# Graph attention: relu in the exponential ring, PSUM banks for side work, grouped outputs, half features

### What is the reference?

```python
def gat_layer(x, adj, W, a_self, a_neigh, b):
    feat = jnp.einsum('nf,hfo->hno', x, W)
    attn_self = jnp.einsum('hno,ho->hn', feat, a_self)
    attn_neigh = jnp.einsum('hno,ho->hn', feat, a_neigh)
    e = attn_self[:, :, None] + attn_neigh[:, None, :]
    e = jax.nn.leaky_relu(e, LRELU_ALPHA)
    e = e + MASK_VAL * (1.0 - adj)[None, :, :]
    alpha = jax.nn.softmax(e, axis=-1)
    out = jnp.einsum('hnm,hmo->hno', alpha, feat) + b[:, None, :]
    out = jnp.transpose(out, (1, 0, 2)).reshape(out.shape[1], -1)
    return jax.nn.elu(out)

def per_graph(x, a):
    h = gat_layer(x, a, W0, a_self0, a_neigh0, b0)
    return gat_layer(h, a, W1, a_self1, a_neigh1, b1)
...
x = x + _L0_xattn_ref(ctx_512, _layernorm(x, axis=-1), ...)
x = x + _L0_ffn_ref(_layernorm(x, axis=-1), ...)
x = x + _L1_xattn_ref(_layernorm(x, axis=-1), ctx_512, ...)
x = x + _L1_ffn_ref(_layernorm(x, axis=-1), ...)
```

### Which lines change?

The relu is written into the slot of the ring of exponentials (SBUF, now six slots) that the mask pass then reads and overwrites, and the two relu banks of PSUM become banks for side work alone; turned tiles keep two banks to themselves, with semaphores of their own. The outputs of a pair are made in one group of matmuls instead of four chunks two steps apart. Each feature matmul group is split into halves, one in its step and one in the next. The 16 mask steps of a later graph are spread over more steps, and several steps of a pair come earlier.

```diff
-        w0_turned, a_blocks = sb("g_w0_turned", [P, KD, F_IN]), sb("g_a_blocks", [P, KD, 2, 2 * GH])
+        a_blocks = sb("g_a_blocks", [P, KD, 2, 2 * GH])
...
+        w0_turned = low[:, :].rearrange("p (k f) -> p k f", k=KD)
...
-        NE = 5
+        NE = 6
...
-        relu_ps = [ps(f"g_relu_ps{i}", [P, N]) for i in range(2)]
+        side_ps = [ps(f"g_side_ps{i}", [P, N]) for i in range(2)]
...
-        MASK_AT = (None, 12, 98, 130)
-        LAG = NT
-        CHUNKS, ROWS, BACK = (9, 11, 13, 15), 14, 21
-        INVERSE, ROW_COPY, DIVIDE, LOW_EXP, ELU = 12, 17, 18, 19, 20
+        MASK_SPAN = (None, (12, 19), (97, 30), (129, 30))
+        LAG, SIDE_LAG = NT, 4
+        ATTEND, ROWS, BACK = 10, 12, 20
+        INVERSE, ROW_COPY, DIVIDE, LOW_EXP, ELU = 12, 15, 16, 17, 18
...
-                if step == 14:
+                if step == 11:
                     found.append(("self", segment + 1))
-                if step in (17, 20, 23, 26):
-                    found.append(("feature", segment + 1, (step - 17) // 3))
+                if step in (15, 18, 22, 25):
+                    found.append(("feature", segment + 1, (15, 18, 22, 25).index(step)))
...
-            order += ([("tile", i)] if i < TILES else []) + extras(i)
+            order += sides_at(i)
...
-                    pe.wait_ge(turn_free, freed_by[u - 1])
-                return turn_ps[u % 2]
+                    pe.wait_ge(side_free, freed_by[u - 1])
+                return side_ps[u % 2]
...
-            def feature(segment, t):
+            def feature(segment, t, half):
...
-                for c in range(chunks):
-                    last = pe.matmul(out[:, :], source(segment, c, t), weights[layer][:, c, :],
-                                     start=(c == 0), stop=(c == chunks - 1))
-                last.then_inc(turned, 1)
+                for c in range(half * 2, min(half * 2 + 2, chunks)):
+                    last = pe.matmul(side_ps[use_of["feature", segment, t] % 2][:, :], source(segment, c, t),
+                                     weights[layer][:, c, :], start=(c == 0), stop=(c == chunks - 1))
+                    if c == chunks - 1:
+                        last.then_inc(side_filled, 1)
...
             def turn(i):
-                out = begin(use_of["tile", i])
+                if i >= 2:
+                    pe.wait_ge(turn_free, i - 1)
                 pe.wait_ge(exp_done, i + 1)
...
-            def attend(pair, k):
+            def attend(pair):
                 segment, q = pair // GP, pair % GP
-                if k == 0:
-                    pe.wait_ge(turn_free, freed("tile", pair * PT + PT - 1))
-                    if pair >= 2:
-                        pe.wait_ge(divided, pair - 1)
-                for a in range(2):
+                pe.wait_ge(turn_free, pair * PT + PT)
+                if pair >= 2:
+                    pe.wait_ge(divided, pair - 1)
+                for k in range(NT):
+                    for a in range(2):
...
-                for k, at in enumerate(CHUNKS):
-                    if (i - at) % PT == 0 and 0 <= (i - at) // PT < PAIRS:
-                        attend((i - at) // PT, k)
-                for kind, *which in extras(i):
+                if (i - ATTEND) % PT == 0 and 0 <= (i - ATTEND) // PT < PAIRS:
+                    attend((i - ATTEND) // PT)
+                for kind, *which in sides_at(i - 1):
+                    if kind == "feature":
+                        feature(*which, 1)
+                for kind, *which in sides_at(i):
...
-                    if i >= 2:
-                        act.wait_ge(expo_ready, i - 1)
-                    act.activation(relu_ps[i % 2][:, :], neigh_ps[head % 2][:, :], ACT.Prelu,
+                    if i >= NE:
+                        act.wait_ge(turned, i - NE + 1)
+                    act.activation(expo[:, i % NE, :], neigh_ps[head % 2][:, :], ACT.Prelu,
...
-                    dve.tensor_tensor_reduce(expo[:, i % NE, :], relu_ps[i % 2][:, :],
+                    dve.tensor_tensor_reduce(expo[:, i % NE, :], expo[:, i % NE, :],
...
                 for graph in range(1, B):
-                    if 0 <= i - MASK_AT[graph] < len(masks[graph]):
-                        step, t = masks[graph][i - MASK_AT[graph]]
-                        step(t)
+                    for n, (step, t) in enumerate(masks[graph]):
+                        if i == MASK_SPAN[graph][0] + n * MASK_SPAN[graph][1] // len(masks[graph]):
+                            step(t)
```

More of the change, by code:

```diff
@@ L124, in gat_step @@
         turned, turn_free = sem("g_turned"), sem("g_turn_free")
+        side_filled, side_free = sem("g_side_filled"), sem("g_side_free")
         attn_done, rows_copied, divided = sem("g_attn_done"), sem("g_rows_copied"), sem("g_divided")
@@ L132, in gat_step, with sides_at @@
         MASK_STEPS = 4 * NT + 1
-        MASK_AT = (None, 12, 98, 130)
-        LAG = NT
-        CHUNKS, ROWS, BACK = (9, 11, 13, 15), 14, 21
-        INVERSE, ROW_COPY, DIVIDE, LOW_EXP, ELU = 12, 17, 18, 19, 20
+        MASK_SPAN = (None, (12, 19), (97, 30), (129, 30))
+        LAG, SIDE_LAG = NT, 4
+        ATTEND, ROWS, BACK = 10, 12, 20
+        INVERSE, ROW_COPY, DIVIDE, LOW_EXP, ELU = 12, 15, 16, 17, 18
         STEPS = TILES + BACK + LAG + 1
-        def extras(i):
+        def sides_at(i):
             segment, step = i // SEG, i % SEG
@@ L181, in load_context @@
                 if g >= 2:
-                    sp.wait_ge(turned, use_of["feature", SEGMENTS.index((0, g - 2)), NT - 1] + 1)
+                    sp.wait_ge(side_filled, use_of["feature", SEGMENTS.index((0, g - 2)), NT - 1] + 1)
                 sp.dma_start(ctx_t[:, g % 2, :], d["ctx_t"][g]).then_inc(ctx_loaded[g], 16)
@@ L186, in load_latent @@
                 if n:
-                    sp.wait_ge(turned, use_of["latent", n - 1] + 1)
+                    sp.wait_ge(side_filled, use_of["latent", n - 1] + 1)
                 heads = slice(n * LH, (n + 1) * LH)
@@ L192, in store_latent @@
             def store_latent(n):
-                sp.wait_ge(turn_free, freed("latent", n))
+                sp.wait_ge(side_free, freed("latent", n))
                 sp.dma_start(d["q_latent"][:, n * LH:(n + 1) * LH, :], q_latent[:, n % 2, :, :]
@@ L205, in _ @@
             load_context(2)
-            sp.wait_ge(turned, use_of["vector", 1] + 1)
+            sp.wait_ge(side_filled, use_of["vector", 1] + 1)
             butterflies.load(sp, 0)
@@ L224, in _ @@
                 if pair:
-                    pool.wait_ge(turned, use_of["rows", pair - 1] + 1)
+                    pool.wait_ge(side_filled, use_of["rows", pair - 1] + 1)
                 pool.tensor_copy(rsum_wide[:, :, :, :], rsums[:, pair % 2, :, :].unsqueeze(3).to_broadcast(
@@ L257, in self_terms @@
                 out = begin(use_of["self", segment])
-                pe.wait_ge(turn_free, freed("vector", layer))
+                pe.wait_ge(side_free, freed("vector", layer))
                 if layer == 0:
@@ L267, in self_terms @@
                                          vectors[layer][:, c, :], start=(c == 0), stop=(c == chunks - 1))
-                last.then_inc(turned, 1)
-            def feature(segment, t):
+                last.then_inc(side_filled, 1)
+            def feature(segment, t, half):
                 layer, graph = SEGMENTS[segment]
-                out = begin(use_of["feature", segment, t])
-                if t == 0:
-                    pe.wait_ge(w_loaded[layer], 16)
                 chunks = (1, KD)[layer]
-                for c in range(chunks):
-                    last = pe.matmul(out[:, :], source(segment, c, t), weights[layer][:, c, :],
-                                     start=(c == 0), stop=(c == chunks - 1))
-                last.then_inc(turned, 1)
+                if half == 0:
+                    begin(use_of["feature", segment, t])
+                    if t == 0:
+                        pe.wait_ge(w_loaded[layer], 16)
+                for c in range(half * 2, min(half * 2 + 2, chunks)):
+                    last = pe.matmul(side_ps[use_of["feature", segment, t] % 2][:, :], source(segment, c, t),
+                                     weights[layer][:, c, :], start=(c == 0), stop=(c == chunks - 1))
+                    if c == chunks - 1:
+                        last.then_inc(side_filled, 1)
             def neighbour(head):
@@ L283, in neighbour @@
                 if h == 0:
-                    pe.wait_ge(turn_free, freed("self", segment))
+                    pe.wait_ge(side_free, freed("self", segment))
                 if head >= 2:
@@ L299, in latent @@
                                          start=(c == 0), stop=(c == KC - 1))
-                last.then_inc(turned, 1)
+                last.then_inc(side_filled, 1)
             def turn(i):
-                out = begin(use_of["tile", i])
+                if i >= 2:
+                    pe.wait_ge(turn_free, i - 1)
                 pe.wait_ge(exp_done, i + 1)
                 for c in range(NT):
```

(53 more changed lines are left out.)

### What does the profiler show before the change?

One profiled execution on the slowest core, in us unless ns is written; L12 is line 12 of the kernel. 1 busy time (PEld: TensorE's weight loads), 2 busy tenths in 40 slices (PEclk: granted clock), 3 DMA queues, 4 the chain that ended last, 5 costly groups with the idle time before them and its releaser, 6 DMA issues. The chain is left out here.

```text
span 2232.8 us, 25642 instructions
## 1 busy us (share of the span) xinstructions
PE 1936.3 (87%) x9052; PEld 1401.2 (63%) x9052; DVE 1402.2 (63%) x2811; ACT 958.5 (43%) x2037; POOL 713.0 (32%) x486
## 2 busy tenths in 40 slices
PE   5798778988345955999999999999768999999998
PEld 4445444454134524788888888888636777777776
DVE  6966888668686152777777777777664334343434
ACT  4766677567211021655555555555341122121221
POOL 0111112112242021655555555555311222222222
PEclk7999999999777975999999999999989999999999
DMA  6001001010330094434443444444200000000002
GB/s 253 17 13 50 12 1 50 13 50 2 138 138 26 1 339 130 106 104 131 106 133 104 129 107 114 123 129 108 67 15 15 29 24 20 29 15 29 29 1 76
DMA packets 75310, 166.00 MB, mean 74 GB/s; under 512 B 7600, under 2 KB 40112, under 8 KB 67632
## 3 DMA queue, kind: packets, MB, share of 16 engines
q1 hardware_dynamic: 72432, 154.60, 23.3%
q10 hardware_dynamic: 2752, 9.77, 1.1%
HBM read 92.51 MB, written 21.50 MB: 51 GB/s over the span
## 5 line engine op out<-in xcount | busy, mean ns | idle before, releaser
L1191 POOL TENSOR_SCALAR x_expo<-x_expo,x_rsums 128x512 f32<-128x512 f32 x256 | 400.3, 1572 | 312.2 <-DVE x_rsums L1369 311.4
L1295 ACT ACTIVATE x_expo<-x_score_ps,x_neg_max 128x512 f32<-128x512 f32 x256 | 176.5, 689 | 208.1 <-DVE x_neg_max L1364 208.0
L399 ACT ACTIVATE g_expo<-g_expo,g_neg_max 128x512 f32<-128x512 f32 x256 | 184.0, 719 | 129.3 <-DVE g_neg_max L559 128.8
L1741 DVE SCALAR_TENSOR_TENSOR f_z<-f_up_ps,f_scale_now,f_silu 128x512 f32<-128x512 f32 x64 | 48.0, 750 | 302.8 <-PE f_up_ps L1590 294.4
L306 PEld LDWEIGHTS g_turn_ps<-ident,g_expo 128*128 128x128 f32 x1024 | 116.2, 147 | 184.6 <-DVE g_probs_t L498 137.5
L1539 POOL TENSOR_TENSOR f_z_low<-f_z,f_z_high 128x512 fp32r<-128x512 f32 x64 | 83.3, 1301 | 455.3 <-ACT f_z_high L1666 455.3
L306 PE MATMUL g_turn_ps<-ident,g_expo 128*128 128x128 f32 x1024 | 172.1, 295 | 62.1 <-DVE g_probs_t L498 56.8
L1388 DVE TENSOR_TENSOR x_probs_low<-x_turn_ps,x_probs_high 128x512 fp32r<-128x512 f32 x256 | 176.5, 690 | 68.7 <-ACT x_probs_high L1320 68.1
L1364 DVE TENSOR_REDUCE x_neg_max<-x_score_ps 128x1 f32<-128x512 f32 x256 | 169.9, 685 | 44.7 <-PE x_score_ps L1204 43.6
L1254 PE MATMUL x_out_ps<-x_o_now,x_latent_high 128*128 128x512 f32 x512 | 192.0, 416 | 4.5 <-DVE x_res L1402 2.3
L1748 DVE TENSOR_TENSOR x_res<-x_res,f_down_ps 128x512 f32<-128x512 f32 x256 | 172.0, 685 | 29.1 <-PE f_down_ps L1601 28.6
(11 more groups left out here) (201 smaller groups left out, 4142.3 us busy)
## 6 DMA issues: line engine op xcount, KB each, us to landing
x_o_now<-o_split SPq DMA_DIRECT2D x32, 1024.0 KB, 5.0
x_k_stack<-x_k_made SPq DMA_DIRECT2D x128, 256.0 KB, 4.6
x_q_stack<-x_q_made SPq DMA_DIRECT2D x128, 128.0 KB, 2.4
o_split<-x_o_made SPq DMA_DIRECT2D x8, 1024.0 KB, 14.3
f_raw<-in_up_gate SPq DMA_DIRECT2D x16, 512.0 KB, 3.7
x_res<-in_x SPq DMA_DIRECT2D x4, 1024.0 KB, 15.1
ffn_w<-in_ffn_w SPq DMA_DIRECT2D x1, 4096.0 KB, 22.3
g_room<-in_down_t SPq DMA_DIRECT2D x4, 1024.0 KB, 6.1
```

What stands on the lines that cost most here:

```text
L399: act.activation(expo[:, n % NE, :], expo[:, n % NE, :], ACT.Exp, bias=neg_max[:, n % 8:n % 8 + 1], scale=-1.0, accum_out=sums[:, n // PT ...
L1191: pool.tensor_scalar(expo[:, n % NE, :], expo[:, n % NE, :], rsums[:, n % 8:n % 8 + 1], None, ALU.mult).then_inc(probs_ready, 1)
L1295: act.activation(expo[:, n % NE, :], score_ps[n % 2][:, :], ACT.Exp, bias=neg_max[:, n % 8:n % 8 + 1], accum_out=sums[:, n % 8:n % 8 + 1]) ...
```

### What were the times without the change?

| what | us |
|---|---|
| median of 3 runs | 2240.31 (2233.64 to 2244.01) |
| the profiled execution's own time | 2234.61 |
| its span in the profile | 2232.8 |
| PE busy | 1936.3 (87%) |
| DVE busy | 1402.2 (63%) |
| ACT busy | 958.5 (43%) |

### Faster or slower?

Slower: a run takes 4.0% more time than it did.

The kernel takes 2329.05 us (2324.68 to 2332.30, 4 runs) against 2240.72 us before: the ratio is 1.0397, 95% interval [1.0367, 1.0428]. It is slower by 88 us. The loss lies in the graph attention: in the two profiled executions, whose spans differ by 97.7 us (2330.5 against 2232.8), the first DVE instructions of the next stage, at 594.47 us of the span before, start 97.0 us later.

What follows compares the result with a forecast made beforehand. The prediction took neither engine as filling the stage: PE and DVE wait for each other in a ping-pong. Terms -30 - 12 - 10 + 30 = -22 us gave 2218 us, range 2186 to 2248 us.

Steps and rivals of the forecast that it cites:

- Work hardly changes; order does.: Graph attention, PE and DVE ping-pong: the change reorders work with hardly any added; perfect overlap worth about 64 us in all.
- The earlier outputs take away 30 us of DVE's wait before the division.: Graph attention: outputs made six steps before the division instead of three, so DVE's 30 us of waiting there should go.
- The group starves DVE for up to 2 us in 16 pairs, 30 us.: Pairs beside layer-1 features: PE's 4.5 us output group outlasts DVE's 3 us of turned tiles, about 30 us back.
- Half features count nothing.: Feature matmuls in halves end no earlier and DVE copies them as many steps behind as before: 0 us counted.
- Separate banks and spread masks win some 22 us.: Spread masks win 12 us over three mask-making stretches; separate side banks free some 10 of PE's 52 us turning wait.
- The strongest way to the other side: The output group starves DVE in all 32 pairs, 64 us against 52 saved: about 2252 us; slower had chance 0.18.

### Why was the prediction wrong?

The forecast was a gain of 22 us, to 2218 us; the kernel lost 88 us.

The main cause is where the change puts the elu of a pair relative to PE's group of outputs. The kernel after with the elu alone moved from step 18 back to step 20 took 2236.7 us instead of 2329.05: that one number is worth 92 us, more than the whole loss. The mechanism follows from the order of the programs. On PE the group of outputs of the next pair stands behind the turn of tile 18. That turn needs the bank that DVE empties with its copy of tile 16, in DVE's step 20. An elu in step 20 comes after that copy and the mask pass behind it, and runs beside the group. An elu in step 18 comes ahead of the copy. In the pair looked at, its 1.1 us and a mask pass of 2.46 us behind it hold up the copies that PE waits for; when PE has them and makes the group in 4.84 us, DVE has no more than two copies and two mask passes left and then idles 3.84 us. Over the whole stage PE's idle time before turning was 170 us (62 us in the kernel before), and 107 us with the late elu; DVE's wait for turned tiles was 78 us (1 us before), and 6 us with the late elu. DVE's waits for turned tiles and for features together fell by 95 us, about the whole gain of 92. The early elu was tried only with the outputs in one group, so the 92 us are the price of the two together.

Each step of the prediction, then:

- **"Work hardly changes; order does."** This failed. The relu moved from PSUM to SBUF, so the mask pass reads two SBUF operands, and it is then held up by POOL's butterflies: 220.4 us of mask passes against 174.2. Moving the relu alone in the kernel before cost 40 us; cutting the butterflies in the kernel after gave 48 us back, and brought the pass from a mean of 861 ns to 687. These blocked passes had no term in the sum. The Trainium skill has it ("SBUF — State Buffer", section "Who interferes with whom"): a DVE instruction with two SBUF inputs contends with a GpSimd instruction that reads SBUF, since its second input comes through a read interface that the two share. The trace agrees: 2.46 us beside a butterfly, 0.68 us elsewhere.
- **The earlier outputs take away 30 us of DVE's wait before the division.** The wait did go, from 30.2 us to nothing. But the step counted the earlier pair steps as a gain alone; that they also move DVE's elu out from beside PE's group was not looked at, and it cost 92 us, three times the 30. The other early steps are a gain, though a smaller one: with all steps of a pair late the kernel took 2252.4 us, with only the elu late 2236.7.
- **The group starves DVE for up to 2 us in 16 pairs, 30 us.** A mechanism that is there, put down to the wrong thing. The waits were 78 us. Yet with the group whole and the steps of a pair as before, the kernel took 2252.4 us, and 2249.7 us in chunks: in this kernel the group costs some 3 us as long as DVE has its elu to do beside it. In the kernel before, where side work shares the two banks, the group alone did cost 36 us; what makes that difference, the banks or another part of the change, was not tried.
- **Half features count nothing.** In the kernel after DVE's wait for features rose from 37 to 74 us; with the late elu it was 51 us, so part of the rise belongs to the same cause. The split itself was not tried alone.
- **Separate banks and spread masks win some 22 us.** There is a gain: with chunks, old steps and the butterflies cut the kernel took 2201.4 us, 39 under the kernel before. Its parts were not told apart, and the wait that the banks were to shorten did not shrink: PE's wait for DVE before turning was 72.5 us in that kernel, against 52.1 before.
- **The strongest way to the other side** named the group in all 32 pairs, at 2252 us. It had the side and the two engines right, but only 12 us of the loss of 88, and put them down to the group alone: it left out the blocked passes and the place of the elu.

The two causes add up almost without touching each other. Cutting the butterflies gave 48 us back in the kernel after, and 48 us in the kernel with chunks and old steps. The group and the early steps together cost 79 us with whole butterflies (2249.7 to 2329.05) and 80 us with cut ones (2201.4 to 2281.3). So the early steps do not need the long mask pass to be dear: with the butterflies cut DVE still waited 62 us for turned tiles. How an elu of 1.1 us then comes to some 2.5 us a pair (an estimate: 80 us over 32 pairs) stays open. In one sum: 2201 for the kernel with chunks, old steps and cut butterflies, +48 for the blocked passes, +3 for the group, +77 for the earlier steps makes 2329.

### What carries over to other kernels?

Where two engines run in program order and hand tiles over through two buffers, a long block of work on one can be hidden beside a long block of the other, and makes both engines wait if they lie one behind the other: here two steps of an elu of 1.1 us were worth 92 us. Before moving either by a step, follow which instruction of the one stands behind which of the other, and keep the two blocks in the same place. Before moving an operand from PSUM to SBUF, look at which engines work on SBUF meanwhile: the profile here shows such a block as longer busy time of the instruction held up, not as a wait, so compare the longest duration of a group with its median (here 2465 against 682 ns), not its mean alone.

### What did the runs show of the hardware?

The mask pass costs the same whether it reads its first operand from PSUM or from SBUF, as long as POOL is quiet: a median of 680 ns before and of 682 ns after. Beside a butterfly of 2.35 us it took up to 2465 ns, and with the first operand in PSUM never more than 693 ns. The same pass before and after (number of passes, then shortest, median and longest in ns, first and last start in us):

```profile
L559 DVE CUSTOM_DVE_ANT_0 g_expo<-g_relu_ps,g_mask x256: 673/680/693, 23.6 to 570.9; 128x512 f32<-128x512 f32 x128
L565 DVE CUSTOM_DVE_ANT_0 g_expo<-g_expo,g_mask x256: 673/682/2465, 23.7 to 670.0; 128x512 f32<-128x512 f32 x128
```

A wait of PE can cost more than its own time. In the kernel after, PE idled 1.62 us before one turn and 1.87 us before the next, made the four transposes of each in 1.12 us (0.66 us elsewhere) and the group behind them in 4.84 us; the first half of that group, 441.9 to 444.4 us, had a granted clock of 0.52, the second half of 1.00, that is 1.2 and then 2.4 GHz. In the kernel with the late elu, where PE had idled 0.62 us, the same 16 matmuls had a clock of 1.00 and took 3.65 us. Not every such wait does it: in the kernel after with the butterflies cut, PE idled 1.81 us before one turn and 0.56 us before the next, and made the group behind them in 3.65 us at a clock of 1.00. The two halves of the group in the kernel after, busy time by stretch (PE, PEld, DVE, ACT and POOL busy with counts, then the granted clock, DMA share and GB/s):

```profile
441.90:444.40 2.50, 2.50 (x9) 0.74 (x10) 2.01 (x6) 2.50 (x7) 0.25 (x1) 0.52 0.00 0
444.40:446.70 2.30, 2.30 (x13) 0.62 (x10) 0.00 (x0) 0.44 (x2) 0.00 (x0) 1.00 0.00 0
```

At the same clock of 1.00, sixteen output matmuls in one go are also cheaper for PE than in four chunks: 3.65 us against four times 1.08 us. Over all pairs it was 132.7 us against 151.5 us in the kernel after with the old steps. In the kernel after itself, at its lower clock, the group took 155.2 us.
